# Attention in groups of two supers, with one ring of four PSUM banks and the output projected two pairs at a time

## The chip, the cores and the metric

The kernel is written in Bass, with the instruction streams of the engines written out by hand, and runs on one core of one Trainium2 chip. The metric is the device time of one execution in microseconds (us); the median of three runs is used. The engines are TensorE (PE, with its weight loads shown apart as PEld), VectorE (DVE), ScalarE (ACT), GpSimd (POOL) and SyncE (SP), which here only issues DMAs.

## The reference

A macaron block over x of 8 x 512 x 128 in float32: half a routed feed-forward, an attention, half a routed feed-forward again, each behind a layer norm without weights and each added to its input.

```python
x = x + 0.5 * ffn(layernorm(x))     # switch routing: 8 experts of 128 -> 512 -> 128, top 1, times its probability
x = x + attention(layernorm(x))     # 16 heads of 64, causal, below
x = x + 0.5 * ffn(layernorm(x))

q, k, v = split_heads(x @ Wq), split_heads(x @ Wk), split_heads(x @ Wv)
q, k = apply_rope(q), apply_rope(k)
sim = einsum('bid,bjd->bij', q, k) * scale        # masked with -inf above the diagonal
attn = softmax(sim, axis=-1)
out = merge_heads(einsum('bij,bjd->bid', attn, v)) @ Wo + bo
```

## The kernel before

Three stages follow one another, with all engines meeting in between: routing and experts of the first feed-forward, the attention, routing's last part and experts of the second. The change touches the attention alone. It works through B = 8 batches of T = 512 tokens, and in each through PAIRS = 8 pairs of heads. One batch with one pair of heads is called a super here; there are NP = 64, numbered n, and two heads of 64 rows fill the 128 partitions.

For each super TensorE does the following, all in `pe_attention` (L554). `proj` (L555) computes k and q into one bank each, from the normalized x transposed (`xTb`) and the weights, in three matmuls of high and low parts. `proj_v` (L565) computes V for half of the tokens and two pairs at once, so that one call stands in each super. `scores(n, c)` (L577) computes a third of the causal scores: c 0 is the last block of 128 queries with 512 keys, c 1 the third block with 384 and the first with 128, c 2 the second with 256. `turn(n, piece)` (L595) transposes the exponentials through TensorE: pieces A0 and A1 belong to c 0, B0 and B1 to c 1, and C to c 2. `AV(n)` (L607) multiplies them with V, twenty matmuls as the profile counts them. `rinv_T(n)` (L636) transposes the reciprocals of the row sums. `Wo(n)` (L626) projects one pair's output and accumulates all eight pairs of a batch in one bank, `bY`.

VectorE takes the row maxima (`row_max`, L709), the two products of rope (`rope_parts`, L716), the reciprocals (`rinv_of`, `rinv_row`, L729 and L725) and the scaled output (`OT_out`, L733). ScalarE takes the exponentials with their row sums (`exps`, L794) and copies the turned pieces and V out of PSUM (`PT_out`, L808, and `v_out`, L819). POOL finishes rope (`roped`, L861). SP writes the eight rows of reciprocals to DRAM and reads them back widened to 128 x 512 (`rinv_wide`, L907), and OT_out waits for that.

Each engine runs its list in order and waits on semaphores. TensorE's order for super n is: scores(n,0), proj_v(n+1), rinv_T(n-1), B0 and B1 of n-1, proj k of n+2, scores(n,1), C of n-1, Wo(n-2), proj q of n+2, scores(n,2), AV(n-1), A0 and A1 of n (L656 to L691). Of the eight PSUM banks the scores use four, as two slots of two (`slot`, L550: a slot is free once the exponentials of two thirds earlier are done). Two, `bT`, form a ring that turned pieces, projections, the transposed reciprocals and the routing steps share: `in_ring` lists the uses in TensorE's order (L498 to L524), and a use waits until the use two places earlier has been read out:

```python
if at > 1:
    e.wait_ge(*read_out(ring_use[at - 2]))
```

AV has bank `bO` to itself and Wo bank `bY`. At the end of a batch `dve_x2` (L698) adds `bY` to the residual, which SP has loaded into the payload tile `PL[0]` (`residual`, L903) and POOL has given the output bias (`bias`, L871), and takes the statistics of the second norm.

Routing and normalization come once a batch, at the end of a super on their engine, by its number p in the batch: p 0 statistics of the next batch, p 1 `dve_x2`, p 2 the router's norm of the batch before, p 3 the attention's norm of the next batch and `routed_T`, p 4 `x_T`, the router's logits (`pe_logits`, L243) and `dve_route` (L250, the one-hot of the chosen expert), p 5 the rank among its tokens (`pe_rank`, L275, which waits for that one-hot) and `dve_position` (L285), p 6 the scatter of the rows.

Of the kernel before, what the change touches and what calls it, by code (L numbers as in the profile page):

```python
# [39 lines left out]
def macaron_kernel(nc, x, wq, wk, wv, wo, bo, sw, sb_, w1, b1, w2, b2,  # L40
# [5 lines left out]
    with ctx:  # L46
# [3 lines left out]
        def sem(name):  # L50
# [79 lines left out]
        OT = [sb(f"OT{i}", [128, T]) for i in range(2)]  # L130
# [21 lines left out]
        bS, bJ, bT, bO, bY = bank[0:3], bank[3], bank[4:6], bank[6], bank[7]  # L152
# [20 lines left out]
        s_S, s_max, s_exp, s_T, s_pt, s_av, s_ot, s_wo, s_x2, s_bo = [sem("a_" + n) for n in (  # L173
            "scores", "max", "exp", "PT", "PT_out", "AV", "OT_out", "wo", "x2", "bo")]
# [323 lines left out]
        def in_ring(*uses):  # L498
            for use in uses:
                ring_at[use] = len(ring_at)  # L500

        in_ring(("x", 0), ("k", 0), ("q", 0), ("k", 1), ("q", 1), ("v", 0))
        for n_ in range(NP + 1):
            b_, p_ = n_ // PAIRS, n_ % PAIRS
            in_ring(*([("v", n_ + 1)] if n_ + 1 < NP else []), *([("i", n_ - 1)] if n_ else []))
            if n_:
                in_ring(("B0", n_ - 1), ("B1", n_ - 1))
            if n_ + 2 < NP:
                in_ring(("k", n_ + 2))
            if n_:  # L510
                in_ring(("C", n_ - 1))
            if n_ + 2 < NP:
                in_ring(("q", n_ + 2))
            if n_ < NP:
                in_ring(("A0", n_), ("A1", n_))
            if p_ == 3 and 0 < b_ < B:
                in_ring(("r", b_ - 1))
            if p_ == 4 and b_ + 1 < B:
                in_ring(("x", b_ + 1))
            if p_ == 4 and 0 < b_ < B:  # L520
                in_ring(("l", b_ - 1))
            if p_ == 5 and 0 < b_ < B:
                in_ring(("c", b_ - 1))
        in_ring(("r", B - 1), ("l", B - 1), ("c", B - 1))  # L524
# [3 lines left out]
        def ring_bank(use):  # L528

            return bT[ring_at[use] % 2]  # L530

        def read_out(use):

            what, n = use
            if what in PIECE:
                return s_pt, 5 * n + PIECE[what]
            return {"k": (s_kr, n + 1), "q": (s_qr, n + 1), "v": (s_vr, n + 1), "i": (s_rr, n + 1), "x": (l_lo, n + 1),
                    "r": (r_xt, B + n + 1), "l": (r_d, B + n + 1), "c": (r_rkr, B + n + 1)}[what]
# [15 lines left out]
        def pe_attention(e):  # L554
# [52 lines left out]
            def AV(n):  # L607
# [3 lines left out]
                wait(e, s_ot, n)  # L611
                def part(kt, q0, moving, start=False, stop=False):
                    for h, rows in heads():
                        v0 = 128 * (n % 2) + DH * h
                        last = nc.tensor.matmul(bO[rows, q0:q0 + moving(h).shape[-1]], V[u % 2][:, kt, v0:v0 + DH], moving(h),  # L615
                                                start=start, stop=stop, skip_group_check=True)
                    return last
# [38 lines left out]
            for n in range(NP + 2):  # L656
                b, p = n // PAIRS, n % PAIRS
                if n < NP:
                    scores(n, 0)
                if n + 1 < NP:  # L660
                    proj_v(n + 1)
                if 0 < n <= NP:
                    rinv_T(n - 1)
                if 0 < n <= NP:
                    turn(n - 1, "B0")
                    turn(n - 1, "B1")
                if n + 2 < NP:
                    proj(n + 2, "k")
                if n < NP:
                    scores(n, 1)  # L670
                if 0 < n <= NP:
                    turn(n - 1, "C")
                if n > 1:
                    Wo(n - 2)
                if n + 2 < NP:
                    proj(n + 2, "q")
                if n < NP:
                    scores(n, 2)
                if 0 < n <= NP:
                    AV(n - 1)  # L680
                if n < NP:
                    turn(n, "A0")
                    turn(n, "A1")
                if p == 3 and 0 < b < B:
# [12 lines left out]

        def dve_x2(e, b):  # L698

            e.wait_ge(s_wo, (b + 1) * PAIRS)  # L700
            e.wait_ge(s_bo, b + 1)
            x_ = PL[0][:, :, XX:XX + D]
            nc.vector.tensor_tensor(x_, bY[:, :].rearrange("p (j d) -> p j d", j=NJ), x_, ALU.add).then_inc(s_x2, 1)
            nc.vector.drain()
            dve_stats(0)
            dve_var(for_router)

        def dve_attention(e):
# [24 lines left out]
            def OT_out(n):  # L733
                e.wait_ge(s_av, n + 1)
                e.wait_ge(rb_ld, 32 * (n + 1))
                wait(e, s_wo, n - 1)
                nc.vector.tensor_tensor(OT[n % 2][:, :], bO[:, :], rB[:, :], ALU.mult).then_inc(s_ot, 1)  # L737

# [17 lines left out]
            for n in range(NP + 1):  # L756
                b, p = n // PAIRS, n % PAIRS
                if n < NP:
                    row_max(n, 0)
                if n:  # L760
                    rinv_row(n - 1)
                if n + 2 < NP:
                    rope_parts(n + 2, "k")
                if n < NP:
                    row_max(n, 1)
                if n + 2 < NP:
                    rope_parts(n + 2, "q")
                if n < NP:
                    row_max(n, 2)
                if n:  # L770
                    OT_out(n - 1)
                if n < NP:
                    rinv_of(n)
                if p == 0 and b + 1 < B:
                    x_stats(b + 1)
                if p == 1 and 0 < b < B:
                    dve_x2(e, b - 1)
                if p == 2 and 0 < b < B:
                    dve_norm(e, b + LN_AFTER, 0, for_router)
                if p == 3 and b + 1 < B:  # L780
                    dve_norm(e, b + 1, 1, for_attention, 1)
                if p == 4 and b + 1 < B:
                    x_low(b + 1)
                if p == 4 and 0 < b < B:
                    dve_route(e, B + b - 1, ring_bank(("l", b - 1)))
                if p == 5 and 0 < b < B:
                    dve_position(e, B + b - 1, b - 1, 0, ring_bank(("c", b - 1)))
            dve_x2(e, B - 1)
# [4 lines left out]
        def act_attention(e):  # L793
# [41 lines left out]
            for n in range(NP + 1):  # L835
                b, p = n // PAIRS, n % PAIRS
                if n + 1 < NP:
                    v_out(n + 1)
                if n:
                    PT_out(n - 1, "B0")  # L840
                    PT_out(n - 1, "B1")
                if n < NP:
                    exps(n, 0)
                if n:
                    PT_out(n - 1, "C")
                if n < NP:
                    exps(n, 1)
# [3 lines left out]
                if p == 3 and 0 < b < B:  # L851
                    act_xT(e, B + b - 1, ring_bank(("r", b - 1)))
                if p == 4 and b + 1 < B:
                    x_high(b + 1)
                if p == 5 and 0 < b < B:
# [4 lines left out]
        def pool_attention(e):  # L860
# [10 lines left out]
            def bias(b):  # L871
                e.wait_ge(x_ld[0], (b + 2) * 16)
                for j in range(NJ):
                    last = nc.gpsimd.tensor_tensor(PL[0][:, j, XX:XX + D], PL[0][:, j, XX:XX + D], bo_bc[:, :], ALU.add)
# [279 lines left out]
```

## Time and profile before

| | |
|---|---|
| median of 3 runs | 1259.59 us (1257.51 to 1262.5) |
| the profiled execution, its own time | 1258.55 us |
| its span in the trace | 1256.7 us |
| TensorE busy | 1070.1 us, 85% |
| weight loads busy | 742.5 us, 59% |
| VectorE busy | 646.1 us, 51% |
| ScalarE busy | 614.6 us, 49% |
| POOL busy | 526.5 us, 42% |
| from the first scores to the last add of the attention | 256.0 to 1089.6 us |
| chain that ended last: share of TensorE | 77% |

The rows of a timeline read: start, duration, engine, line in the kernel, operation, result and operands, shape of the result and of the moving operand, number of instructions merged, and in brackets how long the engine was idle before and what released it. Matmuls overlap and their ends are modelled, so the step from one start to the next says more than a duration. A float32 matmul counts as two instructions.

### The profile page before, as it was taken

The page shows a single profiled execution, that of the slowest core. Times are in us where ns is not written, and L with a number is a line of the kernel's source. Part 1 is how long each engine was busy: PE and PEld are TensorE (multiplying, and loading weights), DVE is VectorE, ACT ScalarE, POOL GpSimd, SP SyncE. Part 2 cuts the span into 40 slices and gives each one's busy share as a digit, 9 for nine tenths or more (in the row PEclk, how much of TensorE's full clock was granted, in tenths as well). Part 3 has the DMA queues.
Part 4 walks back from the last instruction along what each step waited for, and adds up shares of the span by engine and source line. Part 5 has one row for each costly group of instructions (what it writes and reads, how often), then busy time and mean ns, then how long its engine had stood idle before and what let it go on. Part 6 is the DMA issues. An engine that isn't in the chain of part 4 may idle for free.

```text
span 1256.7 us, 24071 instructions
## 1 busy us (share of the span) xinstructions
PE 1070.1 (85%) x7698; PEld 742.5 (59%) x7699; DVE 646.1 (51%) x1816; ACT 614.6 (49%) x1628; POOL 526.5 (42%) x489
## 2 busy tenths in 40 slices
PE   2419999389999999999999999999999999649997
PEld 1316777256666666666666666666666666427775
DVE  6652222256556556656656665665665555322221
ACT  1103333056565666656656556665655666313332
POOL 5654333163445354354444435435544534013332
PEclk9999999689999999999999999999999999859999
DMA  6642221000010010011001001001101101032220
GB/s 181 193 125 85 62 60 50 18 10 26 19 43 18 20 59 20 25 44 35 19 27 52 18 27 52 26 18 44 35 19 33 38 20 41 26 85 63 61 61 20
DMA packets 51198, 58.88 MB, mean 47 GB/s; under 512 B 9424, under 2 KB 36855, under 8 KB 50963
## 3 DMA queue, kind: packets, MB, share of 16 engines
q1 hardware_dynamic: 39010, 37.27, 10.4%
q0 software_dynamic: 6544, 12.87, 3.1%
q10 hardware_dynamic: 5536, 7.37, 2.0%
q8 instruction: 61, 1.00, 0.3%
q14 instruction: 47, 0.38, 0.1%
HBM read 41.51 MB, written 17.13 MB: 47 GB/s over the span
## 4 chain that ended last, share of the span: by engine, by line
PE 77%; ACT 7%; issue 4%; DVE 4%; DMA 2%; POOL 2%; POOLq 2%; ACTq 1%; DVEq 1%; SPq 0%
PE scores L586 14%; PE bank L615 12%; PE bank L604 11%; PE bank L420 6%; PE bank L632 4%; PE bank L413 4%; PE bank L560 3%; ACT payload L817 3%; PE scores L408 3%; ACT V L823 3%; PE bank L562 2%; PE bank L561 2%; PE bank L572 2%; PE scores L399 2%; PE scores L405 2%
## 5 line engine op out<-in xcount | busy, mean ns | idle before, releaser
L865 POOL TENSOR_TENSOR raw<-raw,rope 128x512 f32<-128x512 f32 x128 | 163.3, 1276 | 322.6 <-DVE raw L723 322.6
L817 ACT ACTIVATE payload<-bank 128x512 f32<-128x512 f32 x320 | 179.0, 596 | 157.7 <-PE bank L604 157.3
L713 DVE TENSOR_REDUCE nmax<-scores 128x2 f32<-128x1024 f32 (+3 forms) x256 | 204.6, 820 | 39.1 <-PE scores L591 39.1
L586 PE MATMUL scores<-k_roped,q_roped 64*128 64x512 f32 (+3 forms) x1024 | 202.4, 482 | 0.5 <-POOL q_roped L869 0.3
L722 DVE TENSOR_TENSOR raw<-bank,rope 128x512 f32<-128x512 f32 x128 | 88.5, 692 | 192.5 <-PE bank L562 189.6
L615 PE MATMUL bank<-payload,V 128*64 128x384 f32 (+2 forms) x1280 | 152.3, 384 | 0.0
L869 POOL TENSOR_TENSOR k_roped<-raw 128x512 f32<-128x512 f32 x64 | 81.9, 1279 | 99.4 <-PE scores L591 92.9
L803 ACT ACTIVATE PB<-scores,nmax 128x384 f32<-128x384 f32 (+1 forms) x256 | 118.0, 473 | 10.3 <-DVE nmax L713 1.3
L615 PEld LDWEIGHTS bank<-payload,V 128*64 128x64 f32 x1280 | 81.8, 136 | 60.0 <-issue 45.8
L586 PEld LDWEIGHTS scores<-k_roped,q_roped 64*128 64x128 f32 x1024 | 77.8, 186 | 55.6 <-issue 55.0
L604 PE MATMUL bank<-ident,PB 128*128 128x128 f32 x512 | 73.3, 281 | 39.4 <-ACT V L823 35.9
L454 DVE COPY out_tok<-payload 128x1 int32<-128x1 int32 x80 | 12.3, 154 | 175.5 <-PE bank L422 175.5
L723 DVE STREAM_SHUFFLE raw<-bank 128x512 f32<-128x512 f32 x128 | 93.8, 733 | 0.0
L823 ACT ACTIVATE V<-bank 128x512 f32<-128x512 f32 x64 | 38.2, 597 | 109.3 <-PE bank L574 109.3
L420 PE MATMUL bank<-w2s,payload 128*128 x640 | 87.3, 280 | 2.4 <-DVE OT L455 1.4
L604 PEld LDWEIGHTS bank<-ident,PB 128*128 128x128 f32 x512 | 54.6, 141 | 57.6 <-ACT V L823 50.1
L803 ACT ACTIVATE PA<-scores,nmax 128x512 f32<-128x512 f32 x128 | 86.9, 692 | 0.0
L803 ACT ACTIVATE PC<-scores,nmax 128x256 f32<-128x256 f32 x128 | 59.6, 471 | 52.7 <-DVE nmax L713 52.7
L869 POOL TENSOR_TENSOR q_roped<-raw 128x512 f32<-128x512 f32 x64 | 81.5, 1273 | 9.1
L737 DVE TENSOR_TENSOR OT<-bank,rinv_wide 128x512 f32<-128x512 f32 x64 | 44.3, 692 | 76.0 <-PE bank L615 76.0
L486 POOL DMA_INDIRECT out<-OT,out_tok x40 | 39.1, 978 | 104.9 <-DVE OT L455 104.9
L420 PEld LDWEIGHTS bank<-w2s,payload 128*128 128x128 f32 x640 | 79.5, 195 | 4.2 <-issue 4.1
(150 smaller groups left out, 2081.0 us busy)
## 6 DMA issues: line engine op xcount, KB each, us to landing
rinv_wide<-rinv_rows_d SPq DMA_DIRECT2D x128, 128.0 KB, 2.9
payload<-routed_rows SPq DMA_DIRECT2D x80, 129.0 KB, 2.0
payload<-x_after_ffn SPq DMA_DIRECT2D x16, 256.0 KB, 3.8
routed_rows<-pad SPq DMA_DIRECT2D x16, 129.0 KB, 5.3
payload<-in_L_attn_x SPq DMA_DIRECT2D x8, 256.0 KB, 8.0
raw<-in_L_ffn_w ACTq DMA_DIRECT2D x8, 256.0 KB, 5.0
routed_rows<-pad ACTq DMA_DIRECT2D x8, 129.0 KB, 3.9
rope<-const_rope SPq DMA_DIRECT2D x1, 1024.0 KB
```

What stands on the lines that cost most here:

```text
L420: nc.tensor.matmul(bY[:, 0:D], GT[s % 4][:, 128 * c:128 * c + 128], w2s[:, ds(ex, 1), c, :].rearrange("p o d -> p (o d)"), start=(c == 0), ...
L586: nc.tensor.matmul(S[:, s + h, c0:c0 + 128 * nb], QT[par][rows, 128 * qt:128 * qt + 128], KT[par][rows, 0:128 * nb], start=True, stop=False)
L604: last = nc.tensor.transpose(to[:, 128 * at:128 * at + 128], piece, ident[:, :])
L615: last = nc.tensor.matmul(bO[rows, q0:q0 + moving(h).shape[-1]], V[u % 2][:, kt, v0:v0 + DH], moving(h), start=start, stop=stop, skip_grou ...
L713: last = nc.vector.tensor_reduce(nmax[n % 2][:, :, qt], S[:, s:s + 2, c0:c0 + 128 * nb], AX.X, ALU.max, negate=True)
L722: nc.vector.tensor_tensor(C_, src[:, :], rope[:, o, :], ALU.mult)
L723: nc.vector.stream_shuffle(S_, src[:, :], mask=swap).then_inc(read, 1)
L803: last = nc.scalar.activation(P[c][:, h, c0:c0 + 128 * nb], S[:, s + h, c0:c0 + 128 * nb], ACT.Exp, bias=nmax[par][:, h, qt:qt + 1], accum ...
L817: nc.scalar.activation(to, src, ACT.Copy).then_inc(s_pt, 1)
L823: nc.scalar.activation(V[u % 2][:, 2 * half:2 * half + 2, :], ring_bank(("v", v))[:, :].rearrange("p (j d) -> p j d", j=2), ACT.Copy).then ...
L865: nc.gpsimd.tensor_tensor(S_, S_, rope[:, o + 1, :], ALU.mult)
L869: nc.gpsimd.tensor_tensor(R[:, :], C_, S_, ALU.add).then_inc(done, 1)
```

## The change

The loops of all engines advance by two supers. TensorE's order for a group that starts at the even n is scores(n,0), scores(n,1), rinv_T(n-1), B0, B1 and C of n-1, proj k, V and q of n+2, AV(n-1), scores(n,2), scores(n+1,0), A0 and A1 of n, Wo of the pairs n-2 and n-1, B0 and B1 of n, proj k of n+3, rinv_T(n), scores(n+1,1), scores(n+1,2), C of n, A0 and A1 of n+1, proj V and q of n+3, AV(n). The banks of the old ring, of AV and of Wo form one ring of four, and a claim looks four uses back. Wo accumulates two pairs in a bank of the ring and VectorE adds that into the SBUF tile Y, which holds the residual and the bias from the start of the batch; OT has four buffers. The steps once a batch go by w, the number of the group in the batch: w 0 statistics, w 1 both norms, w 2 `x_T` and `routed_T`, w 3 logits, routing, rank, position and scatter. The arithmetic is the reference's as before; the eight pairs of a batch are summed in four parts.

```diff
-        OT = [sb(f"OT{i}", [128, T]) for i in range(2)]
+        OT = [sb(f"OT{i}", [128, T]) for i in range(4)]
+        Y = sb("y_sum", [128, NJ, D])
...
-        bS, bJ, bT, bO, bY = bank[0:3], bank[3], bank[4:6], bank[6], bank[7]
+        bS, bJ, bT, bO, bY, ring = bank[0:3], bank[3], bank[4:6], bank[6], bank[7], bank[4:8]
...
-            return bT[ring_at[use] % 2]
+            return ring[ring_at[use] % len(ring)]
...
-            if at > 1:
-                e.wait_ge(*read_out(ring_use[at - 2]))
+            if at >= len(ring):
+                e.wait_ge(*read_out(ring_use[at - len(ring)]))
...
             def Wo(n):
-                b, pair = n // PAIRS, n % PAIRS
+                to = claim(e, ("w", n))
                 e.wait_ge(s_ot, n + 1)
-                if pair == 0:
-                    wait(e, s_x2, b)
                 for j in range(NJ):
-                    last = nc.tensor.matmul(bY[:, 128 * j:128 * j + 128], OT[n % 2][:, 128 * j:128 * j + 128], wos[:, pair, :],
-                                            start=(pair == 0 and j == 0), stop=(pair == PAIRS - 1), skip_group_check=True)
+                    at = slice(128 * j, 128 * j + 128)
+                    for m in (n - 1, n):
+                        last = nc.tensor.matmul(to[:, at], OT[m % 4][:, at], wos[:, m % PAIRS, :],
+                                                start=(j == 0 and m < n), stop=(m == n), skip_group_check=True)
                 last.then_inc(s_wo, 1)
...
+                if w == 2 and b + 1 < B:
+                    x_T(b + 1)
+                if w == 2 and 0 < b < B:
                     routed_T(b - 1)
-                if p == 4 and b + 1 < B:
-                    x_T(b + 1)
-                if p == 4 and 0 < b < B:
+                if w == 3 and 0 < b < B:
                     pe_logits(e, B + b - 1, claim(e, ("l", b - 1)))
-                if p == 5 and 0 < b < B:
                     pe_rank(e, B + b - 1, claim(e, ("c", b - 1)))
...
+            def Y_add(n):
+                b, y = n // PAIRS, ring_bank(("w", n))[:, :].rearrange("p (j d) -> p j d", j=NJ)
+                e.wait_ge(s_wo, n // 2 + 1)
+                if n % PAIRS == 1:
+                    e.wait_ge(s_bo, b + 1)
+                if n % PAIRS < PAIRS - 1:
+                    nc.vector.tensor_tensor(Y[:, :, :], y, Y[:, :, :], ALU.add).then_inc(s_ya, 1)
+                    return
+                e.wait_ge(r_sc[0], 64 * (b + 1))
+                nc.vector.tensor_tensor(PL[0][:, :, XX:XX + D], y, Y[:, :, :], ALU.add).then_inc(s_ya, 1)
+                nc.vector.drain()
+                dve_stats(0)
+                dve_var(for_router)
```

VectorE's list for a group becomes:

```python
for n in range(0, NP + 2, 2):
    b, w = n // PAIRS, n % PAIRS // 2
    if n:
        rinv_row(n - 1)
    if n < NP:
        row_max(n, 0)
        row_max(n, 1)
    if n + 2 < NP:
        rope_parts(n + 2, "k")
        rope_parts(n + 2, "q")
    if n:
        OT_out(n - 1)
    if n < NP:
        row_max(n, 2)
        row_max(n + 1, 0)
        rinv_of(n)
    if n:
        Y_add(n - 1)
    if n + 2 < NP:
        rope_parts(n + 3, "k")
    if n < NP:
        rinv_row(n)
        row_max(n + 1, 1)
        row_max(n + 1, 2)
        rinv_of(n + 1)
        OT_out(n)
    if n + 2 < NP:
        rope_parts(n + 3, "q")
    if w == 0 and b + 1 < B:
        x_stats(b + 1)
    if w == 1 and 0 < b < B:
        dve_norm(e, b + LN_AFTER, 0, for_router)
    if w == 1 and b + 1 < B:
        dve_norm(e, b + 1, 1, for_attention, 1)
    if w == 2 and b + 1 < B:
        x_low(b + 1)
    if w == 3 and 0 < b < B:
        dve_route(e, B + b - 1, ring_bank(("l", b - 1)))
        dve_position(e, B + b - 1, b - 1, 0, ring_bank(("c", b - 1)))
```

ScalarE's list for a group: B0, B1 and C of n-1 out, exps(n,0), exps(n,1), v_out(n+2), exps(n,2), A0 and A1 out, exps(n+1,0), B0, B1 and C of n out, A0 of n+1 out, exps(n+1,1), exps(n+1,2), A1 out, v_out(n+3), and the once-a-batch steps at its end. On POOL the bias is one instruction on Y; on SP the residual of a batch is loaded into Y at its first super, once the last add of the batch before is done.

## Rows read from the trace of the kernel before

**Rows 1.** Windows: duration, busy us (instructions) of each engine, granted clock, DMA share, GB/s
```profile
430.00:800.00 370.00, 343.67 (x2723) 233.77 (x2719) 226.76 (x542) 222.41 (x637) 175.55 (x155) 1.00 0.11 33
```

**Rows 2.** Waits of PE, 256 to 1087 us: total us, times, longest us
```profile
PE bank L604 <- ACT V L823: 35.9, 62, 0.6
```

**Rows 3.** Timeline of PE over one super, 704 to 717 us
```profile
704.13 1.09 PE L604 MATMUL bank<-ident,PA 128*128 128x128 f32 x8
705.16 1.13 PE L586 MATMUL scores<-k_roped,q_roped 64*128 64x512 f32 x4
...
706.30 0.39 PE L572 MATMUL bank<-wvs,xTb 128*128 128x256 f32 x1
...
707.12 0.27 PE L639 MATMUL bank<-ident,rinv 128*128 128x128 f32 x1
707.97 1.09 PE L604 MATMUL bank<-ident,PB 128*128 128x128 f32 x8 [0.58 <-ACT V L823]
709.31 0.50 PE L560 MATMUL bank<-xTb,wqk 128*128 128x512 f32 x1 [0.25 <-ACT payload L817]
...
710.21 0.92 PE L586 MATMUL scores<-k_roped,q_roped 64*128 64x384 f32 x4
...
711.53 0.66 PE L604 MATMUL bank<-ident,PC 128*128 128x128 f32 x4
...
714.42 2.38 PE L615 MATMUL bank<-payload,V 128*64 128x384 f32 x20
716.74 1.09 PE L604 MATMUL bank<-ident,PA 128*128 128x128 f32 x8
```

**Rows 4.** Timeline of the other engines; last a row of the page's DMA issues
```profile
706.68 1.21 DVE L713 TENSOR_REDUCE nmax<-scores 128x2 f32<-128x1024 f32 x1
...
709.32 1.08 SPq L914 DMA_DIRECT2D rinv_wide<-rinv_rows_d  x2
...
710.32 0.69 DVE L722 TENSOR_TENSOR raw<-bank,rope 128x512 f32<-128x512 f32 x1 [2.23 <-PE bank L562]
...
710.93 0.73 DVE L723 STREAM_SHUFFLE raw<-bank 128x512 f32<-128x512 f32 x1
...
rinv_wide<-rinv_rows_d SPq DMA_DIRECT2D x128, 128.0 KB, 2.9
```

**Rows 5.** Timeline of routing and norm: a norm, the logits, routing to rank
```profile
717.57 1.80 DVE L229 TENSOR_SCALAR payload<-payload,mv,rstd 128x128 f32<-128x128 f32 x4
...
732.08 1.06 PE L246 MATMUL bank<-swt,xT 128*128 128x8 f32 x8
...
1097.48 0.19 DVE L254 TENSOR_TENSOR lg<-bank,sbias 128x32 f32<-128x32 f32 x1 [3.90 <-PE bank L246]
...
1099.58 0.19 PE L279 MATMUL bank<-cumb,onesb 128*128 128x32 bf16 x1 [2.14 <-DVE cumb L269]
```

**Rows 6.** Head of the attention: timeline, then windows, there and in the second experts
```profile
254.72 0.39 PE L572 MATMUL bank<-wvs,xTb 128*128 128x256 f32 x1 [1.79 <-DVE raw L723]
...
256.01 2.08 PE L586 MATMUL scores<-k_roped,q_roped 64*128 64x512 f32 x4 [0.31 <-POOL q_roped L869]
...
263.04 0.50 PE L560 MATMUL bank<-xTb,wqk 128*128 128x512 f32 x1
...
258.00:261.00 3.00, 3.00 (x15) 2.15 (x10) 1.23 (x1) 1.12 (x2) 2.86 (x3) 0.50 0.00 0
...
1118.00:1122.00 4.00, 4.00 (x9) 2.07 (x9) 0.88 (x3) 1.55 (x2) 0.00 (x0) 0.50 0.38 104
...
1126.00:1130.00 4.00, 4.00 (x18) 3.46 (x17) 0.70 (x4) 1.19 (x2) 0.00 (x0) 0.57 0.01 2
```

**Rows 7.** Timeline: first scores of super 62, and the last add
```profile
1058.06 1.13 PE L586 MATMUL scores<-k_roped,q_roped 64*128 64x512 f32 x4
...
1088.95 0.69 DVE L703 TENSOR_TENSOR payload<-bank,payload 128x512 f32<-128x512 f32 x1 [3.31 <-POOL payload L874]
```

More of the change, by code:

```diff
@@ L496, in macaron_kernel, with in_ring @@
         ring_at = {}
[L498 to L524, printed above, removed]
+        def in_ring(what, n, last=NP):
+            if 0 <= n < last:
+                ring_at[what, n] = len(ring_at)
+        for what, n_ in (("x", 0), ("k", 0), ("q", 0), ("k", 1), ("q", 1), ("v", 0), ("v", 1)):
+            in_ring(what, n_)
+        for n_ in range(0, NP + 2, 2):
+            b_, w_ = n_ // PAIRS, n_ % PAIRS // 2
+            for what, n in (("i", n_ - 1), ("B0", n_ - 1), ("B1", n_ - 1), ("C", n_ - 1), ("k", n_ + 2), ("v", n_ + 2),
+                            ("q", n_ + 2), ("o", n_ - 1)):
+                in_ring(what, n)
+            for what, n in (("A0", n_), ("A1", n_), ("w", n_ - 1), ("B0", n_), ("B1", n_), ("k", n_ + 3), ("i", n_)):
+                in_ring(what, n)
+            for what, n in (("C", n_), ("A0", n_ + 1), ("A1", n_ + 1), ("v", n_ + 3), ("q", n_ + 3), ("o", n_)):
+                in_ring(what, n)
+            if w_ == 2:
+                in_ring("x", b_ + 1, B)
+                in_ring("r", b_ - 1, B - 1)
+            if w_ == 3:
+                in_ring("l", b_ - 1, B - 1)
+                in_ring("c", b_ - 1, B - 1)
+        for what in ("r", "l", "c"):
+            in_ring(what, B - 1)
         ring_use = list(ring_at)
@@ L610, in AV @@
                 e.wait_ge(s_vr, 2 * u + 2)
-                wait(e, s_ot, n)
+                to = claim(e, ("o", n))
                 def part(kt, q0, moving, start=False, stop=False):
@@ L614, in part @@
                         v0 = 128 * (n % 2) + DH * h
-                        last = nc.tensor.matmul(bO[rows, q0:q0 + moving(h).shape[-1]], V[u % 2][:, kt, v0:v0 + DH], moving(h),
+                        last = nc.tensor.matmul(to[rows, q0:q0 + moving(h).shape[-1]], V[u % 2][:, kt, v0:v0 + DH], moving(h),
                                                 start=start, stop=stop, skip_group_check=True)
@@ L655, in pe_attention @@
             proj_v(0)
[L656 to L657 removed]
+            proj_v(1)
+            for n in range(0, NP + 2, 2):
+                b, w = n // PAIRS, n % PAIRS // 2
                 if n < NP:
                     scores(n, 0)
[L660 to L662 removed]
+                    scores(n, 1)
+                if n:
                     rinv_T(n - 1)
[L664 removed]
@@ L677, in pe_attention @@
                 if n < NP:
                     scores(n, 2)
-                if 0 < n <= NP:
-                    AV(n - 1)
-                if n < NP:
+                    scores(n + 1, 0)
                     turn(n, "A0")
                     turn(n, "A1")
-                if p == 3 and 0 < b < B:
+                if n:
+                    Wo(n - 1)
+                if n < NP:
+                    turn(n, "B0")
+                    turn(n, "B1")
+                if n + 2 < NP:
+                    proj(n + 3, "k")
@@ new lines, in pe_attention @@
+                if n < NP:
+                    rinv_T(n)
+                    scores(n + 1, 1)
+                    scores(n + 1, 2)
+                    turn(n, "C")
+                    turn(n + 1, "A0")
+                    turn(n + 1, "A1")
+                if n + 2 < NP:
+                    proj_v(n + 3)
+                    proj(n + 3, "q")
+                if n < NP:
+                    AV(n)
+                if w == 2 and b + 1 < B:
+                    x_T(b + 1)
+                if w == 2 and 0 < b < B:
@@ L834, in act_attention @@
             v_out(0)
[L835 to L838, printed above, removed]
+            v_out(1)
+            for n in range(0, NP + 2, 2):
+                b, w = n // PAIRS, n % PAIRS // 2
                 if n:
@@ L871, in bias @@
             def bias(b):
-                e.wait_ge(x_ld[0], (b + 2) * 16)
-                for j in range(NJ):
-                    last = nc.gpsimd.tensor_tensor(PL[0][:, j, XX:XX + D], PL[0][:, j, XX:XX + D], bo_bc[:, :], ALU.add)
-                last.then_inc(s_bo, 1)
+                e.wait_ge(y_ld, 16 * (b + 1))
+                nc.gpsimd.tensor_tensor(Y[:, :, :], Y[:, :, :], bo_bc[:, :].unsqueeze(1).broadcast_to([128, NJ, D]), ALU.add)\
+                    .then_inc(s_bo, 1)
             pool_rstd(e, 0, for_attention, 1, 2)
@@ L917, in sp_attention @@
             tokens_of(1)
+            residual(0)
             for n in range(NP):
@@ L920, in sp_attention @@
                 rinv_wide(n)
+                if p == 0 and b:
+                    residual(b)
                 if p == 6 and b + 2 < B:
                     tokens_of(b + 2)
-                if p == 7:
-                    residual(b)
         block = ctx.enter_context(nc.Block())
```

111 lines of the change are left out of this document (52 added, 59 removed).

## Prediction

> **What bounds the kernel now.** I read the windows by stage first, then who waited for whom, then the timeline of one super. In the middle of the attention TensorE is busy 343.67 of 370 us at a granted clock of 1.00, VectorE and ScalarE 227 and 222 [rows 1]: TensorE sets the pace and the others have some 40% to spare. What TensorE still waits for there is above all [rows 2] ScalarE's copy of V: 62 waits of a transpose, one a super. It is a claim on the ring of two banks, and so is the wait of the k projection for the copy of a turned piece, the next mark in the timeline of one super [rows 3]. That timeline gives the true price of both, which the modelled ends of matmuls hide. From the A pieces at 704.13 to the next ones at 716.74 is 12.61 us. Start to start its steps take: A pieces 1.03, scores 0 1.14, V 0.82, then 0.85 from the rinv transpose to the B pieces, B pieces 1.34, k 0.90, scores 1 1.32, C with Wo, q and scores 2 2.89 (of which I give scores 2 some 0.7), AV 2.32. Two of these hold a wait. The rinv transpose is one transpose, an eighth of 1.03, so 0.15 to 0.2 of its 0.85 is work; the eight B pieces should take the 1.03 of the eight A pieces. Without the two waits a super is 12.61 - 0.65 - 0.31 = 11.65 us. That is about 1.0 us in each of 64 supers.
>
> From the first scores to those of super 62 is 1058.06 - 256.01 = 802.05 us [rows 6, 7], 62 x 12.61 = 781.8 plus 20. The first two supers lack their predecessors' work (I estimate 3 us less), so the normalization and routing steps cost about 23 us in seven batches, 3.3 us each, part work, part ring waits.
>
> **Part by part: the ring of four banks.** A claim now looks four uses back. I laid out one group of two supers with the steps above, zero at scores(n,0). TensorE: scores 0 and 1 to 2.5, rinv 2.6, B and C of the last super to 4.1, k 5.0, v 5.8, q 6.7, AV 9.0, scores 2 9.8, scores 0 of the second super 10.9, A 11.9, the two-pair Wo 13.6, B 14.7, k 15.6, rinv 15.7, scores 1 and 2 17.8, C and A 19.3, v 20.1, q 21.0, AV 23.3. The instructions on TensorE are the same as in two supers of before; Wo has sixteen matmuls in one go instead of two times eight. So the floor of a group is 23.3 us against 25.2. To cost from nothing to 0.2 us more is open, for the order puts other pairs of steps side by side; I take nothing, as the stretch from C to AV in [rows 3] already shows such seams at full pace.
>
> Do the others keep up? VectorE, with 1.21 for the largest row maximum, 0.69 + 0.73 for each rope pair and 0.69 for an OT output [rows 4]: OT_out(n) comes after the AV, ends at 0.8, rope q to 2.25, the copy of rinv's rows as soon as its transpose is there, 3.1; the k projection, which claims the bank of that transpose, starts at 4.1, so 1.0 us is spare. Row maxima to 5.7, rope k 7.1, rope q 8.5, OT_out 9.8. ScalarE ends the exponentials of scores 1 at about 8.5, and scores 0 of the second super needs them at 9.8; those of the second super end at 21.5, 1.8 us ahead. V's copy now stands behind AV (it overwrites that V buffer) and ends at 9.8, ahead of its claim at 11.4. The widened reciprocals: the load is issued at 709.32, 2.2 us after the transpose at 707.12; the second of the pair half of 1.08 later, landing 2.9 after its issue: 5.6 us [rows 3, 4]. For n-1 that is 8.1 and AV ends at 9.0; for n, whose copy waits 0.8 for rope k, 22.0 against 23.3. POOL's rope for the next group is ready more than 8 us early. **Nothing is late in a plain group**, and the smallest cover is 0.9 us.
>
> **Output for two pairs.** VectorE adds into Y four times a batch instead of once. The new add reads one bank of 512, as the old one at 1088.95 did for 0.69 us [rows 7]; 24 more of them are 17 us on VectorE, which is idle there waiting for Wo; the claim behind it (rinv, 15.6) comes 1.1 us after it ends (14.5). Gain or loss on the path: none; were that cover gone, up to 0.7 us a group. POOL's bias is one instruction over 512 instead of four over 128, and like the residual's load, which now waits for the last add and goes into Y, has a super or more to spare on POOL and SP. SP's one extra wait (the last add of a batch) stands before the next pair's reciprocals, which are not asked for until later.
>
> **The steps once a batch are where it gives back.** They move from one super each to the end of a group, and three of them meet.
> - Statistics at w 0: small instructions on VectorE behind rope q, together less than one norm's 1.80 us [rows 5]; by that bound the copy of rinv's rows slips from 3.1 to 4.3 and k waits 0.2 us. I take nothing.
> - Both norms at w 1: four instructions took 1.80 us with POOL at work [rows 5]; with half of the second beside an idle POOL I estimate 3.1 us for both. VectorE is free at 5.4 and not 2.25, rinv's copy ends at 5.7 and k waits for it, 1.6 us. Six batches have both norms: 9.6 us. Bounds: 0.5 us each if norms run undisturbed, 2.0 if both are slow.
> - x_T and routed_T at w 2: their work, no more than 0.1 us of waiting.
> - **Logits and rank at w 3, next to each other on TensorE.** The rank matmuls need the one-hot of dve_route, which VectorE starts only after OT_out and rope q, 2.25 us after AV; routing then takes from 1097.48 to the rank matmul at 1099.58, 2.1 us [rows 5]. The logits (1.06 us [rows 5]) are done 1.0 us after AV. So TensorE waits 2.25 + 2.1 - 1.0 = 3.3 us with nothing to do; in the kernel before a whole super lay between. Behind it all later scores are queued. Bounds: 1.1 if VectorE were ready at once, 4.3 if the logits hid none of it. Six times before super 62: 19.7 us, and once in the tail.
>
> Sum from the first scores to those of super 62: first group about 21 us (it starts at half clock, as now), 30 x 23.3 = 699, normalization and routing work 7 x 2.4 = 16.8 of the 23 (the rest I count as ring waits; between all and none of them is 6 us), norms 9.6, rank 19.7. That is 766 against 802: 36 us less. Tail: the last Wo carries two pairs (0.9), its reciprocals start behind routing (OT 2 us later), but the bias and residual are in place, so that no 3.3 us pass between Wo and the last add [rows 7]: 1.6 us more than now. Net 34.5 us: 1224 against this execution's own 1258.55.
>
> **The clock.** At the head of the attention TensorE waited 1.79 us at 252.9, and from 256.01 it ran at half: the granted clock was 0.50, and scores 0, v, k and scores 1 lasted to 263.04, 7.03 us where the same four take 1.14 + 0.82 + 0.90 + 1.32 = 4.18 [rows 3, 6]: 2.9 us lost. The waits of under 1 us in the middle of the attention did nothing of the kind [rows 1]. The new 3.3 us wait is longer than the one that did. Bounds for one fall: nothing, to 5.7 us, which the second expert stage would show (PE fully busy and 0.50 from 1118 on, still 0.57 over 1126 to 1130, so some 11.4 us at half) [rows 6]. I take 2.9, the row of this same work: six times 17.2, and 1 us more in the tail. Forecast 1224 + 18 = **1242 us**. The median of the runs is 1.0 us above the profiled one, less than the rounding here.
>
> The Trainium skill, page "TensorE: Matmul & The Clock Gate", in its part on the clock gate, says that the throttled rate is the default and that activity releases it. The row at the head agrees. Its section on a second failure mode says that short idles between groups of matmuls that cycle through PSUM banks can keep the clock oscillating; by that the kernel of before would be slowed already and fewer idles would pay twice, but its granted clock of 1.00 with a 1 us idle in every super says no.
>
> **Rivals.**
> 1. The clock holds through the rank wait. For it: twenty us of dense work stand on either side of the wait, at the head there was little. Against it: the head's wait was only about half as long. 1224 us, 1217 to 1231. Chance 0.24.
> 2. Slower: the clock falls at each wait of over 1.5 us, at the twelve places of norms and rank, and takes long to come back. Twelve times 2.9 gives 1224 + 35 + 1 = 1260, no change; with the 5.7 of the expert stage 1293. It decides from 3.0 us a fall on. Against it: the norm wait is shorter than the one that was followed by a fall, and it stands in dense work. 1260 or more, chance 0.12 (0.08 of it beyond 1266).
> 3. Plain groups do not reach 23.3, as a chain with 0.9 or 1.0 us of cover (reciprocals, rinv's copy, the Y add) is late: 1 us a group is 31 us and leaves 1255 to 1260 with no fall counted twice. Against it: every chain was spare by the durations. Chance 0.14.
> 4. The ring does not do what it says, TensorE's waits being someone else's. The waits name the copies that free exactly those banks; 0.02, at 1270.
> The forecast's case (plain groups at the floor, rank wait with falls, norms without) has 0.48, its own range 1231 to 1252.
>
> **How the numbers follow.** The likeliest case gives 1242. From 1219, which leaves out a part of rival 1, to 1262, which leaves out the long recoveries, about 8 in 10 is held. A measurement of this kernel can tell about 0.5% from no change, 6.3 us. Faster by more: the forecast's case, rival 1 and a little of rival 3, 0.77; within: most of rival 3 and the near half of rival 2, 0.14; slower 0.09.
>
> **What would show it.** Right: ScalarE's V copy and piece copies gone from TensorE's waits; two supers in 23.3 us; a wait of about 3.3 us of the rank matmul for the VectorE one-hot seven times, with scores 0 after it at 2.1 us instead of 1.1; a wait of k for the rinv copy at w 1. Wrong: plain groups above 24 us, a granted clock of 1.00 after the rank waits, or one of 0.5 after the norms.

## The result, and the profile after

The changed kernel takes 1210.64 us (median of 4 runs, 1208.17 to 1212.18) against 1259.15 of the kernel before. The ratio is 0.961, with a 95% interval of 0.9582 to 0.9637: 48.5 us faster. The forecast was 1242 with a range from 1219 to 1262, so the side was right and the size was not: the gain came out nearly three times as large as the 17.6 us that were forecast. The profiled execution took 1208.17 us, with a span of 1206.4.

From the first scores (257.86 us) to those of super 62 (1004.12) it is now 746.3 us instead of 802.05 [rows 6, 7]; that is where the gain lies. In the order of the rows of before, first a plain group of two supers, the timeline of TensorE in the changed kernel:

```profile
859.79 1.13 PE L584 MATMUL scores<-k_roped,q_roped 64*128 64x512 f32 x4
...
862.13 0.33 PE L637 MATMUL bank<-ident,rinv 128*128 128x128 f32 x1
862.30 1.04 PE L602 MATMUL bank<-ident,PB 128*128 128x128 f32 x8
863.17 0.60 PE L602 MATMUL bank<-ident,PC 128*128 128x128 f32 x4
864.15 0.50 PE L558 MATMUL bank<-xTb,wqk 128*128 128x512 f32 x1 [0.38 <-DVE rinv_rows L727]
...
868.77 0.70 PE L584 MATMUL scores<-k_roped,q_roped 64*128 64x256 f32 x4
...
873.23 1.04 PE L602 MATMUL bank<-ident,PB 128*128 128x128 f32 x8
874.02 0.48 PE L558 MATMUL bank<-xTb,wqk 128*128 128x512 f32 x1
...
874.80 0.27 PE L637 MATMUL bank<-ident,rinv 128*128 128x128 f32 x1
875.00 0.92 PE L584 MATMUL scores<-k_roped,q_roped 64*128 64x384 f32 x4
...
877.41 1.04 PE L602 MATMUL bank<-ident,PA 128*128 128x128 f32 x8
878.21 0.36 PE L570 MATMUL bank<-wvs,xTb 128*128 128x256 f32 x1
...
879.78 2.38 PE L613 MATMUL bank<-payload,V 128*64 128x384 f32 x20
...
882.09 1.13 PE L584 MATMUL scores<-k_roped,q_roped 64*128 64x512 f32 x4
```

This group takes 22.30 us. It carries 0.6 us because the copy of rinv's rows stands behind the statistics of w 0 on VectorE and k waits for it (0.38 us of idle above); in the other batches this costs from nothing to 0.5 us. A group without it takes 21.7 us: 8.96 us from its first scores to those of its second super, and 12.73 from there to the next group. The same work of two supers took 25.2 us before, and 23.3 us were forecast. Eight B pieces now take 0.79 (873.23 to 874.02), eight A pieces ahead of V 0.80 (877.41 to 878.21), the rinv transpose ahead of scores 0.20; before, the B pieces and the rinv transpose stood in front of a ring wait [rows 3].

The waits of TensorE in the attention stage (total us, times, longest us). Those on copies of V [rows 2] are gone, those on copies of turned pieces are down to 1.5 us; two others have taken their place, both on VectorE, both at the places of the steps once a batch:

```profile
PE bank L280 <- DVE cumb L270: 31.3, 7, 4.8
PE bank L558 <- DVE rinv_rows L727: 17.2, 10, 2.8
...
PE bank L613 <- ACT payload L837: 1.5, 2, 0.8
```

The first is the rank's wait for the one-hot, once a batch. The timeline around one of them, TensorE, VectorE and POOL:

```profile
533.97 1.06 PE L247 MATMUL bank<-swt,xT 128*128 128x8 f32 x8
...
535.92 0.17 DVE L255 TENSOR_TENSOR lg<-bank,sbias 128x32 f32<-128x32 f32 x1
536.10 1.26 POOL L895 TENSOR_TENSOR raw<-raw,rope 128x512 f32<-128x512 f32 x1 [5.13 <-DVE raw L723]
...
536.43 0.98 DVE L260 TENSOR_TENSOR ldiff<-lg,lmax 128x32 f32<-128x32 f32 x1
...
537.51 1.26 POOL L899 TENSOR_TENSOR q_roped<-raw 128x512 f32<-128x512 f32 x1
537.59 1.23 DVE L263 TENSOR_TENSOR eq<-eq,small 128x32 f32<-128x32 f32 x1
...
539.83 0.18 PE L280 MATMUL bank<-cumb,onesb 128*128 128x32 bf16 x1 [4.80 <-DVE cumb L270]
...
540.05 2.08 PE L584 MATMUL scores<-k_roped,q_roped 64*128 64x512 f32 x4
542.10 1.33 PE L584 MATMUL scores<-k_roped,q_roped 64*128 64x384 f32 x4
```

The wait is 4.8 us, not 3.3: routing takes 3.9 us from 535.92 to the rank, where it took 2.1 in the rows of before [rows 5]. Two small operations, ldiff and eq, last 0.98 and 1.23 us here, while POOL is at work. The scores behind it run at half clock (2.08 us for 1.13 [rows 3]), as the windows of that stretch say (duration, busy us of PE, PEld, DVE, ACT and POOL, granted clock, DMA share, GB/s):

```profile
533.00:536.00 3.00, 2.03 (x22) 1.62 (x18) 2.12 (x6) 1.27 (x4) 0.00 (x0) 1.00 0.17 51
536.00:539.00 3.00, 0.00 (x0) 0.00 (x0) 2.69 (x7) 0.23 (x1) 2.52 (x2) 0.53 0.00 0
539.00:542.00 3.00, 2.17 (x11) 0.96 (x13) 1.86 (x14) 0.00 (x0) 0.00 (x0) 0.50 0.00 0
542.00:545.00 3.00, 3.00 (x33) 2.38 (x30) 0.80 (x2) 0.37 (x1) 2.02 (x2) 0.83 0.11 41
```

The second is k's wait at the head of w 2, behind the two norms. VectorE:

```profile
487.46 4.04 DVE L230 TENSOR_SCALAR payload<-payload,mv,rstd 128x128 f32<-128x128 f32 x8
491.43 0.27 DVE L727 COPY rinv_rows<-bank 8x128 f32<-8x128 f32 x1
...
491.75 0.79 PE L558 MATMUL bank<-xTb,wqk 128*128 128x512 f32 x1 [2.25 <-DVE rinv_rows L727]
```

(The k row of 0.79 us, 0.50 in a plain group, shows the clock at half again; the granted clock was 0.52 over 491.7 to 494.7.) That half group took 13.0 us instead of 8.96. The six batches with both norms had waits of 2.25 to 2.8 us here. In three of them the clock fell behind the wait and the half group took 13.0 us; in the other three, the longest wait among them, it did not, and the half group took 11.5 to 12.0. No run here shows what decides between the two.

### The profile page after: what moved, and what is told of

The parts are those of the page before. It is cut to its first block, busy times and chain, and to the rows that moved or that the text cites. A ratio compares the mean times of both kernels' runs of the same rounds, so it can differ in the third digit from the quotient of the medians.

```text
span 1206.4 us, 24104 instructions
## 1 busy us (share of the span) xinstructions
PE 1027.3 (85%) x7698; PEld 750.8 (62%) x7699; DVE 670.6 (56%) x1840; ACT 590.3 (49%) x1628; POOL 525.6 (44%) x465
## 4 chain that ended last, share of the span: by engine, by line
PE 76%; DVE 9%; issue 5%; DMA 3%; POOL 2%; POOLq 2%; ACTq 1%; ACT 1%; DVEq 1%; SPq 0%
PE scores L584 13%; PE bank L613 12%; PE bank L602 11%; PE bank L421 6%; PE bank L630 5%; PE bank L414 4%; PE scores L409 3%; PE bank L558 3%; PE bank L560 2%; PE bank L559 2%; DVE payload L230 2%; PE scores L400 2%; PE scores L406 2%; PE bank L423 2%; PE scores L408 2%
## 5 line engine op out<-in xcount | busy, mean ns | idle before, releaser
L837 ACT ACTIVATE payload<-bank 128x512 f32<-128x512 f32 x320 | 175.4, 603 | 198.6 <-PE bank L602 198.6
L713 DVE TENSOR_REDUCE nmax<-scores 128x2 f32<-128x1024 f32 (+3 forms) x256 | 198.0, 814 | 10.0 <-PE scores L589 9.6
L310 POOL DMA_INDIRECT routed_rows<-payload,pos x64 | 63.5, 992 | 76.7 <-DVE pos L305 61.6
L584 PEld LDWEIGHTS scores<-k_roped,q_roped 64*128 64x128 f32 x1024 | 80.9, 194 | 22.9 <-issue 20.4
L487 POOL DMA_INDIRECT x_after_ffn<-OT,out_tok x40 | 38.9, 973 | 83.9 <-DVE OT L456 83.9
L558 PE MATMUL bank<-xTb,wqk 128*128 128x512 f32 x128 | 58.0, 453 | 18.6 <-DVE rinv_rows L727 17.2
L737 DVE TENSOR_TENSOR OT<-bank,rinv_wide 128x512 f32<-128x512 f32 x64 | 44.3, 692 | 44.4 <-PE bank L613 35.7
```

Source lines behind the costliest of these rows:

```text
L558: nc.tensor.matmul(to[:, :], wqk[:, o, cols], x_[:, 0, :], start=True, stop=False)
L584: nc.tensor.matmul(S[:, s + h, c0:c0 + 128 * nb], QT[par][rows, 128 * qt:128 * qt + 128], KT[par][rows, 0:128 * nb], start=True, stop=False)
L713: last = nc.vector.tensor_reduce(nmax[n % 2][:, :, qt], S[:, s:s + 2, c0:c0 + 128 * nb], AX.X, ALU.max, negate=True)
L837: nc.scalar.activation(to, src, ACT.Copy).then_inc(s_pt, 1)
```

## The experiments

All were timed in three rounds beside the kernel before, four kernels to a chip. The kernel before had a median of 1256.83 us in the first four and 1258.23 in the second four. Theory S says that the number of blocks of scores sets part of the floor, besides the ring waits; R, M and C are about the steps once a batch and the clock.

**The ring without the new order.** TensorE's, VectorE's, ScalarE's and POOL's lists go back to the order of before. What stays of the new kernel is the ring of four banks with AV in it and the output projected two pairs at a time, with Wo and its add into Y in every second super and POOL's bias at p 2. The lines that matter (others are cut):

```diff
-            return bT[ring_at[use] % 2]
+            return ring[ring_at[use] % len(ring)]
...
-                if n > 1:
+                if n > 1 and n % 2:
                     Wo(n - 2)
...
+                if n > 1 and n % 2:
+                    Y_add(n - 2)
```

> The kernel before with the ring of four banks, AV and a two-pair output projection in it and the adds into Y, but with the old order: one super at a time, each third of the scores by itself, norms, logits and rank in supers of their own. Theory S (the changed kernel's plain group takes 21.7 us and not 23.3 because it has three blocks of scores instead of six, and TensorE loses some 0.4 us at each entry to and exit from a block, as the weights of the 64-row matmuls are not loaded ahead under the 128-row ones): a super takes 11.6 to 11.7 us, since only the two ring waits go, and with no long rank and norm waits the whole is about 1258 - 62 - 4 = 1192 us. Rival W (the steps are shorter because the waits ahead of them are met early, so the ring alone does it): 10.9 us a super, about 1145 us. Rival N (the order, not the ring, removed the waits on the copies): 12.4 to 12.6 us a super, 1245 to 1260 us.

Measured: 1196.69 us, ratio 0.9518 (0.95 to 0.9537). Two supers take 10.40 + 13.27 = 23.67 us; in the second, TensorE's second A piece waits 0.87 us for the add into Y (the largest of its waits in the attention stage):

```profile
PE bank L607 <- DVE y_sum L738: 20.1, 23, 0.9
```

So W falls (10.9 us a super) and N falls (no wait on a copy of V is left). S comes closest, with 11.84 us a super where it said 11.6 to 11.7, and 1197 us where it said about 1192; it had no wait for Y. The ring with the two-pair output, without the new order, gives more than the whole change.

**More blocks of scores.**

```diff
                     scores(n, 2)
-                    scores(n + 1, 0)
                     turn(n, "A0")
                     turn(n, "A1")
+                    scores(n + 1, 0)
...
                     scores(n + 1, 1)
-                    scores(n + 1, 2)
                     turn(n, "C")
+                    scores(n + 1, 2)
```

> The changed kernel with five blocks of scores in a group instead of three: the A pieces stand between scores(n,2) and scores(n+1,0), and the C pieces between scores(n+1,1) and scores(n+1,2). No other engine's list changes. Theory S: each added block costs about 0.4 to 0.5 us, 0.8 to 1.0 a group, so a plain group takes 22.6 and the whole 1236 to 1243 us. Rival W: 21.7 to 21.8 us a group, 1209 to 1213 us.

Measured: 1225.48 us, ratio 0.9756 (0.9733 to 0.9778), 14.8 us more. A plain group takes 10.09 + 12.15 = 22.24 us, 0.55 more for two blocks. The sign is S's and W is excluded; the price of a block is 0.27 us, not 0.4 to 0.5. Neither theory had the number: S expected a group of 22.6 us and a total of 1236 to 1243.

**Depth of the ring.**

```diff
-        bS, bJ, bT, bO, bY, ring = bank[0:3], bank[3], bank[4:6], bank[6], bank[7], bank[4:8]
+        bS, bJ, bT, bO, bY, ring = bank[0:3], bank[3], bank[4:6], bank[6], bank[7], bank[4:7]
```

> The changed kernel with a ring of three banks instead of four; one bank lies idle. If the depth of the ring is what took the waits away, waits of TensorE for copies come back: the claims of k on the second B piece's copy, of C on V's, of A on the first of these, at least 0.5 us each and some 2 us a group, 1265 to 1280 us. If the new order alone had spread the uses so that the copies are in time, no more than 0.3 us a group, 1210 to 1220 us.

Measured: 1356.98 us, ratio 1.0782 (1.0744 to 1.082). A plain group takes some 27.2 us (16.87 + 10.32). Its largest wait of TensorE is AV's claim, which with three banks falls on the copy of a turned piece (the waits between 300 and 1100 us, then one of these places):

```profile
PE bank L613 <- ACT payload L837: 59.5, 28, 2.1
...
525.18 4.07 PE L613 MATMUL bank<-payload,V 128*64 128x384 f32 x20 [2.12 <-ACT payload L837]
```

The AV behind that wait runs at half clock (a granted 0.59 over 525.0 to 529.2) and takes 4.07 us instead of 2.38. The depth of four is needed for the new order, and its loss costs 5.5 us a group where some 2 were expected (1265 to 1280 us in all). With three banks that order is slower than the kernel before with its ring of two and a bank each for AV and Wo.

**Work in the rank's wait.**

```diff
-                    pe_rank(e, B + b - 1, claim(e, ("c", b - 1)))
+                    to = claim(e, ("c", b - 1))
+                    for i in range(36):
+                        nc.tensor.transpose(to[:, 128 * (i % 4):128 * (i % 4) + 128], ident[:, :], ident[:, :])
+                    pe_rank(e, B + b - 1, to)
```

> The changed kernel with 36 spare transposes of the identity into the rank's bank ahead of the rank matmuls in the seven places of w 3, 0.107 us each at full clock, 3.9 us in a wait of 4.8. They do nothing but keep TensorE at work, and the rank matmuls overwrite them. Theory C (behind this wait TensorE runs at half clock, s0 2.05 for 1.04 us and s1 1.73 for 1.30 us): the first scores after each rank take 1.1 us again and 1.4 us is won seven times, about 10 us: 1200 to 1203 us. Rival: the first scores after the wait are slow for another reason (roped q late, a full queue): 1210 us and they stay at 2.1 us.

Measured: 1196.08 us, ratio 0.9523 (0.9497 to 0.9548). The rank still comes when VectorE is done with the one-hot, but the scores behind it run at full clock (the last row is a window as above):

```profile
531.45 4.13 PE L703 MATMUL bank<-ident 128*128 128x128 f32 x36
536.33 0.19 PE L280 MATMUL bank<-cumb,onesb 128*128 128x32 bf16 x1 [0.76 <-DVE cumb L270]
...
536.55 1.13 PE L584 MATMUL scores<-k_roped,q_roped 64*128 64x512 f32 x4
...
536.00:539.00 3.00, 2.67 (x30) 1.64 (x31) 1.59 (x12) 0.00 (x0) 0.00 (x0) 1.00 0.00 0
```

The stretch from first scores to super 62 is 11.2 us shorter, 1.8 in each of six batches. The expected 10 us was right within what that stretch shows. The total fell by 14.6 us, to below the expected 1200 to 1203; some 2 us of this lie between the chips, whose kernels before differ by as much. Theory C stands: keeping TensorE at work that does nothing wins 11 us.

**Logits and routing earlier.** The two calls are taken from the end of w 3; the lines that insert them:

```diff
                     turn(n, "A1")
+                if w == 3 and 0 < b < B:
+                    pe_logits(e, B + b - 1, claim(e, ("l", b - 1)))
                 if n:
                     Wo(n - 1)
...
                     rinv_of(n)
+                if w == 3 and 0 < b < B:
+                    dve_route(e, B + b - 1, ring_bank(("l", b - 1)))
                 if n:
                     Y_add(n - 1)
```

> The changed kernel with the logits in w 3 moved ahead of the two-pair Wo and the routing on VectorE ahead of the add into Y, so that the rank at the end of the group finds its one-hot ready. Theory R (the 4.8 us that the rank waits and the half clock behind it are the whole price of putting logits, routing and rank together): both go, seven times 4.8 + 1.4 and up to 1.8 more in the half group behind, 45 to 55 us less, 1156 to 1166 us, with at most 1 us of it given back by the later add. Rival: routing on VectorE in the middle of the group makes rope k, rinv's copy and the V projection late by its 2 us, and TensorE waits there instead: 1170 to 1185 us.

Measured: 1174.91 us, ratio 0.9336 (0.9319 to 0.9353), 35.7 us less. The half group ahead of the rank is 13.84 us instead of 18.81; the one behind it stays at 10.4 instead of 8.96, now at full clock (granted 1.00), because k waits 1.2 us for the copy of rinv's rows, which stands behind the position on VectorE. No wait appeared in the middle of w 3, so the rival's place is wrong although its total fits; theory R had the place and some 10 us too much.

**Norms in the middle of w 1 and w 2.** Both are taken from the end of w 1; the lines that insert them:

```diff
                     rinv_of(n)
+                if w == 1 and 0 < b < B:
+                    dve_norm(e, b + LN_AFTER, 0, for_router)
+                if w == 2 and b + 1 < B:
+                    dve_norm(e, b + 1, 1, for_attention, 1)
```

> The changed kernel with the two norms taken from the end of w 1 into the middle of w 1 and of w 2, where VectorE waits 1.5 us for Wo in any case. Theory M (VectorE is late at the head of w 2, and the k projection waits there for the copy of rinv's rows, 2.5 to 4.0 us of a first half group of 13.0 that otherwise takes 9.0): the first half of each w 2 group comes down to 9.0 to 9.3 us, 6 x 3.3 plus 1.5 twice, 18 to 23 us less, 1188 to 1193 us. Rival: the 13.0 us come from something else in w 2 (the head of statistics, a slow load): no more than 5 us less.

Measured: 1185.62 us, ratio 0.9422 (0.9405 to 0.9439), 25.0 us less. The first half of every w 2 group is at 8.96 to 9.15 us. Theory M holds; the total came out 2 us better than it said. These 25 us include the falls of the clock behind the norm wait, which went with it.

**Both moves.**

> The two moves together. If the waits of rank and norms are separate, the savings add: 65 to 75 us under the changed kernel, 1136 to 1146 us, and eight batches take 4 x 21.7 + 2.3 = 89 to 90 us each. If they are one lateness of VectorE, the sum is smaller than either's total by 10 us or more.

Measured: 1152.18 us, ratio 0.9165 (0.9146 to 0.9184), 58.5 us less than the changed kernel. From first scores to super 62 the two moves save 31.2 and 20.1 us alone and 53.1 together: the waits are separate. The 65 to 75 us expected inherit what R had too much. Of TensorE's waits in that stretch the largest is:

```profile
PE bank L561 <- DVE rinv_rows L731: 7.2, 7, 1.2
```

**The old order with the add into Y moved.** The call of Y_add(n - 2) stands ahead of rope_parts(n + 2, "q") instead of behind rinv_of(n).

> The old order with the ring of four banks (two supers took 10.40 + 13.27 us, of which 0.87 us is TensorE's second A piece waiting for the add into Y), and that add moved two steps earlier on VectorE, ahead of rope q. Theory S (what the order is worth apart from the waits is the switches between kinds of matmul): two supers take 22.8 us, no wait for Y is left, 28 us less than the old order before, about 1168 us; against a plain group of 21.7 us in the new order that leaves 1.1 us for three blocks of scores fewer. Rival: the wait moves on to another claim and the two supers keep 23.4 us or more, 1185 to 1197 us.

Measured: 1162.30 us, ratio 0.9238 (0.9222 to 0.9253). Two supers take 12.18 + 10.39 = 22.57 us, with no wait for Y. The rival falls; S is right in kind, with 22.57 for its 22.8 and 6 us less in the total, which leaves 0.9 us and not 1.1 for three blocks fewer. TensorE in its timeline:

```profile
703.08 0.27 PE L642 MATMUL bank<-ident,rinv 128*128 128x128 f32 x1
703.19 1.03 PE L607 MATMUL bank<-ident,PB 128*128 128x128 f32 x8
703.98 0.48 PE L563 MATMUL bank<-xTb,wqk 128*128 128x512 f32 x1
...
712.27 1.09 PE L607 MATMUL bank<-ident,PA 128*128 128x128 f32 x8
713.30 1.13 PE L589 MATMUL scores<-k_roped,q_roped 64*128 64x512 f32 x4
```

The same eight transposes take 0.79 us ahead of k and 1.03 ahead of the scores.

## Why the prediction was wrong

**The step that failed is the floor of a plain group, 23.3 us, where 21.7 was measured.** With 30 groups that is 48 us, more than the whole miss. It has two parts, which the old order with the wide ring (22.57 us) tells apart.

- 0.7 us: the two ring waits of a super were read too small, 0.65 and 0.31 us. The prediction took for the B pieces the 1.03 us of the A pieces, but those stand ahead of scores. Ahead of k the B pieces take 0.79, and the A pieces themselves take 0.80 where the new order puts them ahead of V. The rinv transpose ahead of B takes 0.11, not 0.15 to 0.2. Measured, the steps with a wait shrink from 0.85 to 0.11 and from 1.34 to 0.79: 0.74 and 0.55 us, 1.3 us a super.
- 0.9 us: the prediction took the floor as the sum of the old steps, as the instructions are the same, and for the new neighbours it left open "from nothing to 0.2 us more" and no gain. A group of the new order has three blocks of scores where two supers of the old have six. Three take 21.7, five 22.24, six 22.57. The run with five only moves the A pieces and C in between two thirds of the scores, and there an added block costs 0.27 us besides its matmuls. From three to six it is 0.29 each, but those two orders differ in more than the blocks, so this second figure agrees and does not prove.

Where a block's price comes from is less clear. The weight loads of the changed kernel stand idle ahead of the first scores of this block; inside it the next loads of keys follow on, but those of the mask (L587) stand idle too:

```profile
859.79 0.30 PEld L584 LDWEIGHTS scores<-k_roped,q_roped 64*128 64x128 f32 x4 [0.17 <-issue]
860.32 0.10 PEld L587 LDWEIGHTS scores<-masks,eyes 64*128 64x128 bf16 x2 [0.24 <-issue]
...
860.81 0.30 PEld L584 LDWEIGHTS scores<-k_roped,q_roped 64*128 64x128 f32 x4
```

Over the attention the idle time of the weight loads ahead of the scores fell and that ahead of AV rose; first before, then after (total us, times, longest us):

```profile
PEld scores L586 <- issue: 55.0, 176, 0.7
PEld bank L615 <- issue: 45.8, 256, 0.2
...
PEld bank L613 <- issue: 70.0, 319, 0.7
PEld scores L584 <- issue: 20.4, 79, 2.7
```

Yet AV takes 2.3 us from start to start in both kernels, and with five and with six blocks (the last experiment) the idle time ahead of the scores is 29.6 and 56.9 us, which does not rise evenly with the blocks as the time does. So this idle time is no measure of the price. The Trainium skill, page "TensorE: Matmul & The Clock Gate", section "Step-by-step: what each phase is for", says that loads of weights are pulled ahead of running matmuls if their row groups don't conflict or if they go to the background buffer. The idle load at 859.79 would fit a load for 64 rows that is not pulled ahead under a full-height matmul, but no run here varied the height of a tile alone. The price of a block is shown; its mechanism stays open.

**What was right in kind and off in size.**
- Rank wait: foreseen at its place, seven times, at 3.3 us; it was 4.8. Routing took 3.9 us instead of 2.1, because two of its operations lasted until POOL's rope beside them had ended. The 2.1 came from the row at the end of the attention, where POOL is idle. Six times it is 9 us.
- Norm wait: foreseen at 1.6 us, measured at 2.25 to 2.8 of idle, and 4.0 where the half clock came behind it. Both norms took 4.04 us and not 3.1. Over the six batches the first halves of w 2 cost 20.2 us more than plain ones, against 9.6; two others cost 3 us.
- Clock: the fall behind the rank wait came, but cost 1.4 to 1.9 us in the half group behind it and not 2.9 (10 us instead of 17 over six). It also came behind the norm wait in three of six batches, which the forecast's case had without; this is inside the 20.2 us.
- Head: the first two supers took 16.9 us against 21; there the clock was already full at the first scores (1.13 us), although TensorE had waited 2.5 us for them. This is 4 us.
- The tail, from super 62 to the last add: 34.1 us (1004.12 to 1038.19) against 30.9, so 3.2 more, where 1.6 and 1 for the clock were foreseen; its last AV and Wo ran at half clock.

The first scores and the last add of the attention:

```profile
257.86 1.13 PE L584 MATMUL scores<-k_roped,q_roped 64*128 64x512 f32 x4 [2.49 <-POOL q_roped L899]
...
1038.19 0.69 DVE L748 TENSOR_TENSOR payload<-bank,y_sum 128x512 f32<-128x512 f32 x1 [3.84 <-PE bank L630]
```

Together: 48 us (plain groups) and 4 (head) less, 13.6 (norms) and 9 (rank) more, 7 (clock) less, 0.6 (tail) more; the normalization and routing work itself came to 16.4 us, where 16.8 were counted. That is some 36 us less within the attention. The attention began 1.9 us later (257.86 against 256.01), which leaves the 34 us between 1242 and the profiled execution's 1208.17. The errors on norms and rank hid nearly half of the error on the plain groups, so the forecast looks closer than its floor was.

**What was right.** The wait that the change removes and the engine that paces; that the add into Y, the bias and the residual are hidden in this order; that the grouping gives some of the gain back at w 1 and w 3, and through which wait. Rival 3, a chain late in plain groups, did not come; rival 4 fell. Rival 2, a fall of the clock at norms and rank, came in its condition at nine of its twelve places, but each fall was short.

## What to carry to other kernels

Take the length of a step from a place with the same neighbour, not only the same instructions; a step that ends at a switch to another kind of matmul holds that switch, and a bound for a new order must allow for fewer switches as well. When a loop is grouped, look at the steps that come once in many turns: two that need each other across engines should not end up side by side, and a step behind the last wait of a group belongs into an idle stretch in the middle. Here these places were worth more than the grouping, 58.5 us against some 27 (0.9 us in each of 30 groups, an estimate from the runs with 21.7 and 22.57 us): the old order with the wide ring ran in 1162 us, the new one with its batch steps moved in 1152.

## What the runs showed of the hardware

- Small VectorE operations with two operands in SBUF ended only with the POOL operation beside them: ldiff and eq, of 128 x 32, took 0.98 and 1.23 us and ended 0.05 us behind the ends of POOL's two 1.26 us operations. The same two take 0.19 us where POOL is idle (rows below, at the end of the attention). The Trainium skill, page "SBUF — State Buffer", section "🔬 SBUF: two separate sides", describes the pair of ports that the two engines share as an exclusive lock for the whole instruction, and the rows agree.
- Transposes of the identity, whose results nobody reads, kept the granted clock at 1.00 through a 4.8 us wait and paid 11 us.
- A wait of 2.25 us of TensorE was followed by half clock in one batch and by full clock in another (k rows of 0.79 and 0.50 us at 491.75 and 591.25).

```profile
1024.79 0.19 DVE L260 TENSOR_TENSOR ldiff<-lg,lmax 128x32 f32<-128x32 f32 x1
...
1025.16 0.19 DVE L263 TENSOR_TENSOR eq<-eq,small 128x32 f32<-128x32 f32 x1
```
